# A fused two-layer graph kernel: smaller prologue pieces, loads in due order, two matrix products recast, and a new order around the seam of the layers

## What was changed

- A piece of the prologue is four tiles instead of eight (`PTL = 4`), 12 pieces instead of 6, with four buffers for x and h, two for the turned tile and two for `c1`; the lead over the sums is 8 steps instead of 12.
- The queue loads x pieces and matrix chunks interleaved, in the order in which they are due, and starts the loads of slots 2 and 3 as each ring slot is summed.
- The bias of the products with `[Wg, W1]` is added by DVE on the way from PSUM to SBUF, in place of two PE products and an ACT copy.
- The score column is column 129 of the product that makes `H`, in place of a product with one column for each tile.
- There are four mask buffers instead of two. The masks of slots 0 and 1 (second half) are made within epilogue 10, those of slot 2 within epilogue 11; the early pieces of slots 0 and 1 are cut differently: columns 3072 to 5120 both ahead of epilogue 11, 5120 to 5632 after it, 5632 to 6144 at the end.

```diff
@@ -99,9 +99,11 @@
     QS = SUPER * NC
     QN = NG * NC
     PW = GT * P
-    PTL = 8
+    PTL = 4
     PC = PTL // CB
     PU = 4
+    XB = 4
+    KNOWN = (N - 2 * PW, N - PW)
...
-        mask = [sb(f"mask{i}", [P, HALF], U8) for i in range(2)]
-        maxes = sb("maxes", [P, SLOTS1, 3])
+        mask = [sb(f"mask{i}", [P, HALF], U8) for i in range(4)]
+        maxes = sb("maxes", [P, SLOTS1, 4])
...
+        mixed0 = [bank(2), bank(3)]
...
@@ -333,9 +333,9 @@
         @block.sync
         def _(sp):
             def load_piece(n):
-                if n >= 2:
-                    sp.wait_ge(*piece_act.at(n - 2, "h"))
-                sp.dma_start(tiles(x8[n % 2], PTL), by_tile(x)[:, n * PTL:(n + 1) * PTL, :]).then_inc(x_loaded[n % 2], 16)
+                if n >= XB:
+                    sp.wait_ge(*piece_act.at(n - XB, "h"))
+                sp.dma_start(tiles(x8[n % XB], PTL), by_tile(x)[:, n * PTL:(n + 1) * PTL, :]).then_inc(x_loaded[n % XB], 16)
 
             def load_chunk(q):
                 g, c = chunk_at(q)
@@ -350,29 +350,31 @@
                 cols = slice(v * VB * P, w * VB * P)
                 sp.dma_start(slot[s][:, cols], adj_tiles[k, :, cols]).then_inc(half_full[s][v // (VU // 2)], 16)
 
-            def load_half(k, s, c):
-                for v, w in LOADS[c]:
-                    load_units(k, s, v, w)
-
             load_piece(0)
             sp.dma_start(parts_sb[:], by_part).then_inc(consts_in, 16)
             sp.dma_start(rows_sb[:], by_row.partition_broadcast(P)).then_inc(consts_in, 16)
             load_piece(1)
-            for q in range(RINGS):
-                load_chunk(q)
-            for n in range(2, NP):
-                load_piece(n)
+            load_chunk(0)
+            load_piece(2)
+            load_chunk(1)
+            load_chunk(2)
+            load_piece(3)
+            load_chunk(3)
             ahead = [(s, v, w) for c in range(2) for s in range(EARLY) for v, w in LOADS[c]]
             for q in range(RINGS, QN):
+                if q % (SUPER * PC) == 0 and XB <= q // (SUPER * PC) + 2 < NP:
+                    load_piece(q // (SUPER * PC) + 2)
                 load_chunk(q)
                 if q >= QN - 3 * NC and q % 2 == 0 and ahead:
                     s, v, w = ahead.pop(0)
                     load_units(s, s, v, w)
 
-            sp.wait_ge(chunk_summed, QN)
             for s in range(EARLY, SLOTS1):
                 for c in range(2):
-                    load_half(s, s, c)
+                    for v, w in LOADS[c]:
+                        upto = (s - EARLY) * N + w * VB * P
+                        sp.wait_ge(chunk_summed, QN - max(RINGS - -(-upto // CHUNK), 0))
+                        load_units(s, s, v, w)
...
-                    act.wait_ge(*piece_pe.at(n, f"turn{i}"))
-                    if n >= 1:
-                        act.wait_ge(*piece_pe.at(n - 1, "mix3"))
-                    act.activation(xnT8[:, i * BANK:(i + 1) * BANK], ep[i], ACT.Copy).then_inc(piece_act["xnT"].sem, 1)
-
-            def piece_mixed(n, these):
-                for i in these:
-                    act.wait_ge(*piece_pe.at(n, f"mix{i}"))
-                    if i == 0 and n >= 1:
-                        act.wait_ge(c1_stored, 16 * n)
...
+                if n >= 2:
+                    act.wait_ge(*piece_pe.at(n - 2, "mix1"))
+                act.activation(xnT8[n % 2], ep[0], ACT.Copy).then_inc(piece_act["xnT"].sem, 1)
 
             def piece_exp(n):
                 act.wait_ge(*piece_vec.at(n, "zsub"))
                 act.activation(zbuf[:, 1], zbuf[:, 0], ACT.Exp).then_inc(piece_act["exp"].sem, 1)
-                piece_mixed(n, (1, 2))
-
-            def piece_last(n):
-                piece_mixed(n, (3,))
-                act.wait_ge(*piece_act.at(n, "mix3"))
-                act.dma_start(by_tile(carry)[:, n * PTL:(n + 1) * PTL, 0:2 * P], tiles(c1_8, PTL)).then_inc(c1_stored, 16)
-
-            piece_parts = {1: piece_seed_x, 2: piece_h, 4: piece_seed_h, 5: piece_normed,
-                           8: piece_turned, 9: lambda n: piece_mixed(n, (0,)), 10: piece_exp, 11: piece_last}
+
+            def piece_store(n):
+                act.wait_ge(*piece_vec.at(n, "c1_1"))
+                act.dma_start(by_tile(carry)[:, n * PTL:(n + 1) * PTL, 0:2 * P],
+                              tiles(c1_8[n % 2], PTL)).then_inc(c1_stored[n % 2], 16)
+
+            piece_parts = {0: piece_seed_x, 1: piece_h, 2: piece_seed_h, 3: piece_normed, 4: piece_turned, 6: piece_exp,
+                           8: piece_store}
 
             def load_carry(g):
                 act.dma_start(carry_in, by_tile(carry)[:, bass.ts(g, GT), :]).then_inc(carry_loaded, 16)
@@ -530,8 +520,22 @@
                 if g + 1 < NG:
                     load_carry(g + 1)
 
+            def masks(i, s, c):
+
+                i, s = at_slot(i, s)
+                n = nth(i, s, c)
+                act.wait_ge(half_full[s][c], 16 * len(LOADS[c]) * (i + 1))
+                if not (isinstance(n, int) and n < 4):
+                    act.wait_ge(half_max, n - 3)
...
+                act.activation(mask[buf][:], slot[s][:, c * HALF:(c + 1) * HALF], ACT.Relu,
+                               scale=STEEP, bias=ones[:]).then_inc(mask_ready, 1)
+
             def epilogue(g):
                 epi_exp(g)
+                if g == NG - 2:
+                    masks(0, 0, 1)
+                    masks(0, 1, 1)
                 ln_seed(epi_act, epi_vec, g, "out", estat)
                 seed_next(g)
                 epi_turn(g)
@@ -539,27 +543,15 @@
                 if g + 1 < NG - 1:
                     copy_acc(g + 1)
 
-            def masks(i, s, c):
-
-                i, s = at_slot(i, s)
-                n = nth(i, s, c)
-                act.wait_ge(half_full[s][c], 16 * len(LOADS[c]) * (i + 1))
-                if not (isinstance(n, int) and n < 2):
-                    act.wait_ge(half_max, n - 1)
-                buf = n % 2 if isinstance(n, int) else c
-                act.activation(mask[buf][:], slot[s][:, c * HALF:(c + 1) * HALF], ACT.Relu,
-                               scale=STEEP, bias=ones[:]).then_inc(mask_ready, 1)
-
-            early_masks = [[0], [1], [2, 3]]
-
             for v in range(-LEAD, NP * PU):
...
-                    gumbel()
                 for part, n in due(piece_parts, v):
                     part(n)
+                if v == 2 - LEAD:
...
             for stored in h_stored:
+                act.wait_ge(stored, 16 * (NP // XB))
+            for stored in c1_stored:
                 act.wait_ge(stored, 16 * (NP // 2))
-            act.wait_ge(c1_stored, 16 * NP)
             load_carry(0)
             copy_acc(0)
             for g in range(NG - 1):
@@ -568,9 +560,8 @@
                     for c in range(2):
                         act.activation(r_parts[64 * c:64 * c + 64, :], r_row[64 * c:64 * c + 64, c * HALF:c * HALF + LW],
                                        ACT.Copy, scale=SLOPE).then_inc(r_hi_ready, 1)
-                if g >= NG - 4:
-                    for n in early_masks.pop(0):
-                        masks(0, n % EARLY, n // EARLY)
...
+                    masks(0, g - (NG - 4), 0)
             copy_acc(NG - 1)
 
 
@@ -618,7 +609,7 @@
                     if not (start and s == 2 and base == 0):
...
                         evacuate1(i, s - 2, base - 1, start and s == 2)
                     ahead = (i, s + c, 1 - c) if (here if c == 0 else not last) else None
-                    if ahead:
+                    if ahead and not (start and s == 2 and c == 0):
                         masks(*ahead)
                     evacuate1(i, s - 2, base, start and s == 2)
...
@@ -631,13 +622,14 @@
 
             last = NG - 1
             epi_exp(last)
+            masks(0, 2, 0)
             ln_seed(epi_act, epi_vec, last, "out", estat)
+            relus(0, 2, 0)
+            masks(0, 2, 1)
             seed_next(last)
             epi_turn(last)
             epi_r(last)
-            masks(0, 2, 0)
             exps(0, 0, 0, True)
-            relus(0, 2, 0)
             exps(0, 1, 0, True)
             exps(0, 0, 1, True)
             for s in range(2, SLOTS1):
...
@@ -666,39 +658,34 @@
 
             def piece_turn(n):
                 pe.wait_ge(*piece_vec.at(n, "xn"))
-                if n == 0:
-                    pe.wait_ge(attend.sem, attend.all(1))
-                else:
-                    pe.wait_ge(*piece_act.at(n - 1, "mix3"))
-                for i in range(2):
-                    for t in range(4):
-                        mm = pe.transpose(ep[i][:, t * P:(t + 1) * P], tiles(xn8[n % 2], PTL)[:, 4 * i + t, :], ident[:])
-                    mm.then_inc(piece_pe["turn"].sem, 1)
-
-            def piece_mix(n, these):
-
-                if n == 0:
-                    pe.wait_ge(bias_ready, 4)
-                for i in these:
-                    pe.wait_ge(*piece_act.at(n, f"mix{i - 2}" if i >= 2 else "xnT1"))
```

(148 more changed lines are left out.)

47 lines of the change are left out of this document (20 added, 27 removed).

## The computation

```python
N, D = 6144, 128
h = relu(layernorm(x))
# layer 0
xn = layernorm(h, g_in, b_in)
gate = hard_softmax(xn @ Wn + bn + gumbel(u))[:, 1]
view2 = (adj * gate[:, None] * gate[None, :]) @ xn
f = sigmoid(concat([xn, view2]) @ Wg + bg)
x = x + layernorm(f * (xn @ W1 + b1) + (1 - f) * (view2 @ W2 + b2) + h, g_out, b_out)
# layer 1
h = relu(layernorm(x))
H = h @ W.T + b
s, r = H @ a_s, H @ a_r
e = where(adj > 0, leaky_relu(adj * s + adj * r.T, 0.2), -9e15)
x = x + softmax(e, axis=1) @ H
```

## Baseline

| what | value |
|---|---|
| time, median of 3 (lowest to highest) | 1655.62 us (1653.44 to 1656.43) |
| the profiled execution: its time, its span | 1653.15 us, 1651.4 us |
| mean granted TensorE clock, share of full | 0.979 |
| busy over the span: PE, DVE, ACT | 91%, 73%, 62% |
| 240 to 620 us (380 us): PE, DVE, ACT busy | 376.6, 193.1, 41.1 us; DMA share 0.88, 317 GB/s |
| 660 to 680 us (20 us): PE, DVE, ACT busy | 1.8, 19.5, 0.6 us |
| 760 to 1600 us (840 us): PE, DVE, ACT busy | 784.4, 808.1, 811.6 us; DMA share 0.47 |
| waits of ACT for a free mask in 760 to 1600 us | none listed; masks waited 12.2 us for loads of the matrix |

### One profiled run, no edit

How to read it: one execution, slowest core, us unless ns; L and a number is a source line. 1 busy time by engine, 2 the same in 40 slices (tenths; PEclk the granted TensorE clock), 3 DMA queues, 4 the chain that set the end, 5 groups by cost and what they waited for, 6 DMA issues and landing times.

```text
span 1651.4 us, 19998 instructions
## 1 busy us (share of the span) xinstructions
PE 1496.9 (91%) x6829; PEld 1074.3 (65%) x6829; DVE 1206.8 (73%) x1725; ACT 1018.8 (62%) x955; POOL 2.1 (0%) x13
## 2 busy tenths in 40 slices
PE   3699999999999999189999999999999999999998
PEld 2355544444455444178878787878788787878787
DVE  5422135444444577899999999999999999999990
ACT  4323100000010212199999999999999999999994
POOL 0000000000000000000000000000000000000000
PEclk9899999999999999589999999999999999999999
DMA  5378698888889986335444444444444544445410
GB/s 200 117 283 286 230 333 303 301 306 309 307 308 350 375 301 216 153 120 176 161 170 167 159 159 159 166 174 175 159 159 162 181 171 160 159 160 174 176 56 11
DMA packets 113322, 338.07 MB, mean 205 GB/s; under 512 B 8576, under 2 KB 57728, under 8 KB 94848
## 3 DMA queue, kind: packets, MB, share of 16 engines
q1 hardware_dynamic: 81792, 312.36, 53.5%
q10 hardware_dynamic: 31488, 25.17, 4.6%
HBM read 321.77 MB, written 15.73 MB: 204 GB/s over the span
## 4 chain that ended last, share of the span: by engine, by line
PE 70%; ACT 12%; issue 9%; DVE 7%; DMA 1%; ACTq 0%; DVEq 0%; SPq 0%
PE psum L710 28%; PE psum L821 24%; PE psum L812 8%; ACT probT L603 6%; ACT mask L550 4%; PE psum L791 2%; PE psum L783 2%; DVE stage L1176 1%; PE psum L687 1%; PE psum L721 1%; ACT feats L454 1%; PE psum L696 1%; PE psum L735 1%; ACT early L593 1%; DVE early L1123 1%
## 5 line engine op out<-in xcount | busy, mean ns | idle before, releaser
L821 PE MATMUL psum<-probT,feats 128*128 128x256 f32 x2304 | 560.6, 386 | 59.2 <-ACT probT L603 59.0
L710 PE MATMUL psum<-ring_mem,gated 128*128 128x512 f32 x1152 | 511.7, 597 | 9.9 <-DMA ring_mem<-in_adj_cols_dram 9.9
L821 PEld LDWEIGHTS psum<-probT,feats 128*128 128x128 f32 x2304 | 415.1, 190 | 132.6 <-ACT probT L603 85.9
L710 PEld LDWEIGHTS psum<-ring_mem,gated 128*128 128x128 f32 x1152 | 218.5, 192 | 261.7 <-issue 249.8
L603 ACT ACTIVATE probT<-psum 128x1024 f32<-128x1024 f32 x288 | 294.0, 1021 | 17.1 <-PE psum L812 17.1
L1185 DVE CUSTOM_DVE_ANT_0 stage<-stage,mask 128x3072 f32<-128x3072 f32 x48 | 161.2, 3359 | 9.1 <-DVE stage L1176 9.1
L1185 DVE CUSTOM_DVE_ANT_0 early<-early,mask 128x3072 f32<-128x3072 f32 x44 | 147.8, 3359 | 8.4 <-DVE early L1176 8.4
L812 PE MATMUL psum<-ident,early 128*128 128x128 f32 x1152 | 151.4, 275 | 1.7 <-ACT early L593 1.7
L812 PE MATMUL psum<-ident,stage 128*128 128x128 f32 x1152 | 149.7, 273 | 1.5 <-ACT stage L593 1.5
L812 PEld LDWEIGHTS psum<-ident,early 128*128 128x128 f32 x1152 | 134.9, 142 | 21.8 <-issue 6.3
L812 PEld LDWEIGHTS psum<-ident,stage 128*128 128x128 f32 x1152 | 133.2, 140 | 20.5 <-issue 3.5
(11 more groups left out here) (123 smaller groups left out, 1116.5 us busy)
## 6 DMA issues: line engine op xcount, KB each, us to landing
ring_mem<-in_adj_cols_dram SPq DMA_DIRECT2D x144, 1024.0 KB, 5.3
early<-in_adj_dram SPq DMA_DIRECT2D x72, 768.0 KB, 5.5
stage<-in_adj_dram SPq DMA_DIRECT2D x72, 768.0 KB, 5.5
early<-in_adj_dram SPq DMA_DIRECT2D x72, 256.0 KB, 3.1
stage<-in_adj_dram SPq DMA_DIRECT2D x72, 256.0 KB, 3.2
scratch<-carry ACTq DMA_DIRECT2D x12, 768.0 KB, 7.9
carry<-scratch ACTq DMA_DIRECT2D x6, 1024.0 KB, 6.0
scratch<-in_x_dram SPq DMA_DIRECT2D x6, 512.0 KB, 4.4
```

What stands on the lines that cost most here:

```text
L710: mm = pe.matmul(acc0[g % 3], gated[:, c * CB + j, :], slot0[:, j, :], start=c == 0 and j == 0, stop=c == NC - 1 and j == CB - 1)
L821: mm = pe.matmul(acc1[qs], feats[:, blk, :], probT[v % 2][:, j * 2 * P:(j + 1) * 2 * P], start=blk == 0, stop=blk == NT - 1)
```

## Forecast, written ahead of the run

PE bounds the kernel up to 650 us once sums run, the first piece's chain before, DVE then ACT at the seam, ACT layer 1. 24 + 8 + 12 + 9 - 12 + 14 = 55 us gives 1600.6, kept as 1604 (1590 to 1624).

## Measured

The kernel now needs 3.6% less time.

The changed kernel takes 1595.32 us (median of 4 runs, 1594.45 to 1601.04) against 1654.53 us (1653.26 to 1656.43) for the kernel before: ratio 0.9641, 95% interval 0.9614 to 0.9669. Timed a second time beside the kernel before it took 1596.49 us (1594.66 to 1597.27), ratio 0.9656 (0.9640 to 0.9672). The first profiled execution took 1601.04 us with a span of 1599.3 us, the longest of its four; a second one had a span of 1592.9 us.

A forecast was written before the change was run, and what follows sets the result against it.

The forecast's parts named there:

- start: Before the first sum: with pieces of four tiles it runs near 26 us instead of 49.78, 24 us earlier.
- bias: Prologue on PE: the 48 bias products, 0.24 us each in the chain, go away, about 12 us saved.
- score column: PE work: one-column products taking 10.5 us become one column more in the product for H, 9 us saved.
- seam: Between layers: early piece leaves epilogue 11, about 10 us; 512 columns left and no mask before first exponential, 4 more.
- the wait for a chunk: PE's 9.9 us wait for a chunk, from loads queued out of turn, should mostly go: 8 us.
- the waits opened by small pieces: Prologue: a piece of four must pass DVE and ACT every 13.5 us; PE waits about 1 us each, 12 us lost.
- four mask buffers bring nothing by themselves in layer 1: Layer 1: it stays bound by ACT and no mask waited for a buffer, so four buffers bring nothing.
- the full DMA engines: DMA engines, already 0.88 busy in the middle: with longer hand-overs, the reason to forecast 1604 us instead of 1600.6.

## Afterwards

### Why the prediction held, and which of its steps did not

I had forecast 1604 us, between 1590 and 1624, from a sum of six terms (1600.6 us); 1595.3 and 1596.5 us were measured. The kernel is faster, by 3.4 to 3.6%, mainly because the sums of layer 0 start 26.5 us earlier (23.05 instead of 49.58 us; about 5 of these come back as waits later); the load order, a shorter seam and less work for PE add the rest. Four terms were close (start, bias, score column, seam), two were off in size (the wait for a chunk, the waits opened by small pieces), and one loss wasn't in the sum. The two gave more than forecast, by 5 and 6 us, and the loss took 7 to 13 us: that the sum came so near is in part luck.

- **Start: 24 us forecast, 26.5 measured.** The mechanism is the one forecast: ACT's pass over a piece takes 1.66 us instead of 3.19. With pieces of four and the old lead of 12 steps the first sum came at 28.09 us; with the bias products put back on PE at 23.70 us; in the kernel before, with one load moved, at 49.70 us. So 21.5 us come with the smaller pieces and what else changed in the prologue, of which the bias is 0.65, and 5.0 us from the shorter lead, nothing from the load order. No run changed the size of the pieces alone. The 5 us of the shorter lead are no gain in the end: with the long one PE passes a piece in 13.36 us, with the short one in 13.88, and the sums beside the prologue ended at 186.63 and 187.48 us.
- **Waiting for a chunk: 8 us forecast, 13.4 measured.** In the kernel before, the fifth chunk's load stood in the queue behind a load of x that waited for a free buffer; it went out at 74.98 us. Moving that one load back made it go out at 54.75 us, and alone brought the kernel from 1653.5 to 1641.7 us. The term was too small because it took the wait of 9.9 us only: behind it the granted clock was 0.71 of full over 12 us, and 16 products took 10.19 instead of 7.03 us. The Trainium skill, "TensorE: Matmul & The Clock Gate", section "HAM oscillation — how this bites in real kernels", describes this: a wait for DMA leaves the next products on the lower clock. The trace agrees here. In the changed kernel the clock fell as well behind waits for DVE of 4.22 and 7.29 us, to 0.60 and 0.64, but it stayed at 1.00 behind one of 3.17 us, so not every wait had this price.
- **Bias off PE: 12 us forecast, 11 of PE work measured.** PE has 0.92 us less to do per piece of four. Put back with nothing else changed, the products cost the kernel 4.6 to 7.1 us, since PE now waits in every piece and a little over half of their time fits into that; the next term is the other half of this one.
- **Waits opened by pieces of four: -12 us forecast, about -6 measured.** I had reasoned that 10 us of DVE per piece and the hand-overs to ACT would make PE wait 1 us in each. 13.88 against 13.36 us per piece over 11 pieces is 5.7 us. DVE was busy 79.1 us over nine pieces (42.12 to 167.20 us), 8.8 us each. And the cause was another: with pieces of four and the lead of 12 steps PE didn't wait from the third piece on, so these waits come with the shorter lead, not with the size of the pieces. The step also forgot that the kernel before waited as well, 0.78 us per piece of eight.
- **Score column: 9 us forecast, 9.6 of PE work measured.** The product for H with one column more takes 275 ns as before. With the loads of slots 0 and 1 spread, the 108 chunks took 420.6 us with 6.1 us of waits and slow products; before, 427.5 with 3.4. That leaves 414.5 against 424.1 us.
- **Seam: 14 us forecast, 12.6 measured.** From the last sum to the first turn it takes 36.85 us instead of 49.45. As forecast, a DVE piece moved out of the last epilogue into a time in which DVE had waited 9.09 us for a mask. With the old order put back it took 48.4 us there and the kernel 14 to 16 us longer. That four mask buffers bring nothing by themselves in layer 1 is borne out: it takes 943.6 us before, 943.9 after and 943.5 with four buffers and the old order.
- **Not in the sum: late epilogues.** While slots 0 and 1 load, the DMA engines are full (409 GB/s), and the load of 1 MB for epilogue 8 (768 KB of carried tiles and 256 KB of x) takes 28 to 32 us to land. PE waits 3.2 to 7.3 us for what follows from it. In the kernel before the same load took 24.6 us, DVE's chain behind it was as long (19.4 us), and it ended 1.5 us ahead of PE. In the slower of the two profiled executions of the changed kernel, PE's wait was 7.29 us: 7.6 come from the later landing and 1.1 from PE's being there sooner, less the 1.5 of slack. At epilogue 9 nothing was gained from the score column: from the product for H of epilogue 8 to the turn of epilogue 9 it takes 34.55 us before and 34.48 after, since DVE sets the pace there with its early piece. The 0.9 us that PE saved made its wait 4.22 us instead of 3.40, and behind the longer wait the clock fell and eight products took 5.86 instead of 3.60 us. This is why the stretch that lost 9.6 us of work became 3.5 us longer in one execution and 2.6 us shorter in the other. With the loads of slots 0 and 1 spread out the 1 MB landed in 10.5 us, PE's wait for epilogue 8 vanished, the sums ended 10.4 us sooner than in the slower execution, and the kernel took 1590.6 us. I had named the full DMA engines as a reason to keep less of the sum, and no more than that. The Trainium skill, "DMA: Bandwidth & Descriptors", section "Issuing engines are not separate DMA queues", says that DMAs started by ACT and by SyncE run on the same 16 DMA engines and interleave; the traces agree, as the load issued by ACT slows from 10.5 to 32.2 us when SyncE's queue loads more.

Added up for the slower profiled execution, the terms give 67.4 us, less 13.1 for the stretch of the 108 chunks; the span became 52.1 us shorter. The 2 us left over lie mostly in the stretch beside the prologue and aren't explained.

In which way the DMA engines share out their time between the two queues, and why the landing differs by 4 us between two executions and by 4 to 8 us from the kernel before, no run here shows.

### What to carry to other kernels

Look in a queue for a load that waits for a buffer and stands ahead of one that is due: moving it took three lines here and gave 11 us. Where a pipeline's first stage stands alone at the start, halving its pieces can nearly halve the start (49.6 to 28.1 us here, together with the rest of the change), but a shorter lead may give its gain back in the steady state, so compare the end of the stretch and not its begin. After PE has been relieved, look again at every hand-over: where another engine sets the pace the saving only lengthens PE's wait. And price a wait of PE with the slower products behind it, 1.6 to 3.2 us a time here behind waits of 4.2 to 9.9 us, and nothing behind waits of 3.2 and 3.4 us.

### What the runs showed of the hardware

- Waits of PE of 3.17 and 3.40 us left the granted clock at 1.00 in the 6 us behind them; one of 4.23 us was followed by 0.62 over 7 us, and one of 7.29 us by 0.64 over 6 us. At epilogue 8 the first execution paid 1.5 us more for eight products than the second, whose wait was 4 us shorter.
- A product over 129 columns took 275 ns, as one over 128 did; a product over one column took 240 ns. Such products overlap: eight in a row took 1.05 us with 129 columns and 0.95 us with one. A single column is almost as dear as 128.
- The same wait came back to the hundredth of a microsecond in kernels whose loads differed (4.22 us for epilogue 9 in the changed kernel and with the loads of slots 0 and 1 spread), where only engines took part; where a transfer ended it, it differed by 4.1 us between two executions of one kernel.
